# Window attention, then row attention: another order of three engines where the first stage hands over to the second, and a bank of its own for the last row

## What was changed

In TensorE's list, `project_h(0)` moves ahead of chunk 15's `transpose_o`, `project_fg(1)` behind it, and `gate_scores(0)` ahead of chunk 15's `project`. ScalarE moves g of row 0 before it loads the sigmoid table, and makes the first gates before it moves g of row 1. VectorE moves h of row 0 ahead of f of row 1 and does the last residual add ahead of f of row 2. The f and g of row 1 lie in a bank that they share with row 3. The last row accumulates in the banks of the queries and h, its transposition waits for the last `move_h`; its copy is split between VectorE and ScalarE, and its store between the queues of SP and ScalarE. In the second loop `transpose_residual` goes ahead of the last `gate_scores`.

```diff
-        h_bank, gate_bank, y_bank = qk_bank, s_bank, pt_bank
-        gn_bank = ((qk_bank[:, 0], o0_bank), (o0_bank, o1_bank))
+        h_bank, gate_bank = qk_bank, s_bank
+        gn_bank = ((qk_bank[:, 0], o0_bank), (o0_bank, o0_bank))
         def fg_bank(i):
-            return qk_bank[:, i] if i < 2 else o_bank[i % 2]
+            return o_bank[(i + 1) % 2] if i else qk_bank[:, 0]
+        def y_bank(i):
+            return pt_bank if i < CHUNKS - 1 else qk_bank
...
                 sp.wait_ge(y_ready, i + 1)
-                for dram, sbuf in pieces(out_rows, y_out[u], i // ROWS, i % ROWS):
+                if i == CHUNKS - 1:
+                    sp.wait_ge(y_last, 1)
+                for dram, sbuf in pieces(out_rows, y_out[u], i // ROWS, i % ROWS, (0, 1) if i < CHUNKS - 1 else (0,)):
                     sp.dma_start(dram, sbuf).then_inc(stored[u], 16)
...
             def project_fg(i):
                 pe.wait_ge(x1n_ready, i + 1)
-                if i < 2:
+                if i == 0:
                     pe.wait_ge(v_moved, 2 * (CHUNKS - 1))
+                elif i == 1:
+                    pe.wait_ge(o_ready, 2 * CHUNKS - 1)
                 elif i == 2:
-                    pe.wait_ge(o_ready, 2 * CHUNKS - 1)
-                elif i == 3:
                     pe.wait_ge(ot_moved, CHUNKS)
-                elif i >= 4:
+                else:
                     pe.wait_ge(g_moved, G_PARTS * (i - 1))
...
             def project_h(i):
...
-                    pe.wait_ge(g_moved, 2 * G_PARTS)
+                    pe.wait_ge(g_moved, G_PARTS)
...
             def transpose_residual(i):
-                if i:
+                if i == 0:
+                    pe.wait_ge(x1_done, X1_PARTS * CHUNKS)
+                elif i < CHUNKS - 1:
                     pe.wait_ge(y_ready, i)
                 else:
-                    pe.wait_ge(x1_done, X1_PARTS * CHUNKS)
+                    pe.wait_ge(h_moved, CHUNKS)
...
             transpose_o(i - 1)
-            project_fg(1)
             weigh_values(i, 0)
             pe.wait_ge(ot_moved, i)
             weigh_values(i, 1)
             project(i - 1)
+            project_h(0)
             transpose_o(i)
+            project_fg(1)
+            gate_scores(0)
+            project(i)
             project_fg(2)
-            project_h(0)
-            project(i)
-            gate_scores(0)
             for i in range(CHUNKS):
...
+                transpose_residual(i)
                 if i == CHUNKS - 2:
                     pe.wait_ge(gate_ready, i + 1)
                     gate_scores(i + 1)
-                transpose_residual(i)
                 gate_values(i)
...
             move_o(i - 1)
-            act.preload_act_table(ACT.Sigmoid)
             act.wait_ge(g_cleared, UNROLL)
             move_g(0)
+            act.preload_act_table(ACT.Sigmoid)
             move_o(i)
+            gates(0)
             move_g(1)
-            gates(0)
             move_g(2)
...
+            i = CHUNKS - 1
+            act.wait_ge(y_done, i + 1)
+            act.wait_ge(stored[i % Y_BUFS], sum(transfers(k % ROWS) for k in range(i % Y_BUFS, i, Y_BUFS)))
+            act.activation(y_out[i % Y_BUFS][:].rearrange("s (p q) b c -> s q p (b c)", q=2)[:, 1],
+                           y_bank(i)[:, 1, 0:T // 2].rearrange("s (p x) -> s p x", p=2), ACT.Identity).then_inc(y_last, 1)
+            act.wait_ge(y_last, 1)
+            act.wait_ge(y_ready, CHUNKS)
+            for dram, sbuf in pieces(out_rows, y_out[i % Y_BUFS], i // ROWS, i % ROWS, (1,)):
+                act.dma_start(dram, sbuf).then_inc(stored[i % Y_BUFS], 16)
...
             def finish(i):
...
+                q = 2 if i < CHUNKS - 1 else 1
...
             move_f(0)
             x1_statistics(i - 3)
-            move_f(1)
             normalize_o(i, 0)
             normalize_o(i, 1)
             add_residual(i - 1)
+            move_h(0)
+            move_f(1)
+            add_residual(i)
+            move_f(2)
             x1_statistics(i - 2)
-            move_f(2)
-            move_h(0)
-            add_residual(i)
```

More of the change, by code:

```diff
@@ L251, in shifted_window_then_row_attention @@
         y_done, y_ready = sem("y_done"), sem("y_ready")
+        y_last = sem("y_last")
         stored = [sem(f"stored{u}") for u in range(Y_BUFS)]
@@ L702, in transpose_residual @@
                         at = i * T + (2 * p + q) * P
-                        pe.matmul(y_bank[:, q, p * P:(p + 1) * P], image[:, at:at + P], ident[:, :], start=p == 0, stop=False,
+                        pe.matmul(y_bank(i)[:, q, p * P:(p + 1) * P], image[:, at:at + P], ident[:, :], start=p == 0, stop=False,
                                   is_transpose=True, skip_group_check=True)
@@ L715, in gate_values @@
                                 at = p * P + b * C
-                                last = pe.matmul(y_bank[s * W:(s + 1) * W, q, at:at + C], gate_t[i % 2][rows, p, s, b],
+                                last = pe.matmul(y_bank(i)[s * W:(s + 1) * W, q, at:at + C], gate_t[i % 2][rows, p, s, b],
                                                  h_tok[i % 2][rows, s, p, b], start=False, stop=p == 1 and b == 1,
@@ L1047, in finish @@
                     dve.wait_ge(stored[i % Y_BUFS], sum(transfers(k % ROWS) for k in range(i % Y_BUFS, i, Y_BUFS)))
-                dve.tensor_copy(y_out[i % Y_BUFS][:].rearrange("s (p q) b c -> s q p (b c)", q=2),
-                                y_bank[:, :, 0:T // 2].rearrange("s q (p x) -> s q p x", p=2)).then_inc(y_ready, 1)
+                q = 2 if i < CHUNKS - 1 else 1
+                dve.tensor_copy(y_out[i % Y_BUFS][:].rearrange("s (p q) b c -> s q p (b c)", q=2)[:, 0:q],
+                                y_bank(i)[:, 0:q, 0:T // 2].rearrange("s q (p x) -> s q p x", p=2)).then_inc(y_ready, 1)
             i = CHUNKS - 1
```

## What the kernel has to compute

```python
def _L0_conv_ref(x, ...):                    # shifted 8x8 windows, two heads
    ...
    sim = jnp.where(mask, -jnp.inf, q @ k * scale + rel_pos)
    out = softmax(sim) @ v                   # then W_out, b_out, rolled back
def _L1_conv_ref(x, Wf, bf, Wg, bg, Wh, bh): # gates within an image row
    f, g, h = x @ Wf + bf, x @ Wg + bg, x @ Wh + bh
    return jnp.einsum('bhij,bhjo->bhio', sigmoid(f @ g.T), h)
x = x + _L0_conv_ref(_gn(x), ...)            # x: (4, 64, 64, 64) f32
x = x + _L1_conv_ref(_gn(x), ...)            # _gn: group norm, 32 groups of 2 channels
```

## The kernel as it stood

| | |
|---|---|
| timed runs | 178.94, 175.17, 178.89 us (median 178.89) |
| profiled execution | 175.0 us, its span 173.3 us |
| busy share of the span | TensorE 90%, VectorE 78%, ScalarE 65%, GpSimd 52% |
| granted TensorE clock | 0.999 of full speed |
| TensorE busy, 120 to 125 us | 2.80 of 5.00 us |
| TensorE busy, 140 to 165 us | 25.00 of 25.00 us |
| pace of the second loop: gate scores on the chain of waits | at 136.63 and 139.33 us, 2.70 us apart |

### Its profile

One profiled execution on the slowest core, in us unless ns is written; L12 is line 12 of the kernel. 1 busy time (PEld: TensorE's weight loads), 2 busy tenths in 40 slices (PEclk: granted clock), 3 DMA queues, 4 the chain that ended last, 5 costly groups with the idle time before them and its releaser, 6 DMA issues.

```text
span 173.3 us, 8329 instructions
## 1 busy us (share of the span) xinstructions
PE 156.7 (90%) x3632; PEld 119.7 (69%) x3632; DVE 134.4 (78%) x306; ACT 112.5 (65%) x194; POOL 90.4 (52%) x171
## 2 busy tenths in 40 slices
PE   4777999999999999999999999998399999999971
PEld 4666686777778677776776776775278687777850
DVE  0447998899999789879777997999389877777731
ACT  2443889789788688877978786659524664645530
POOL 8998725763676874477447568652131643230000
PEclk9999999999999999999999999999999999999999
DMA  6996960000000000000000000000003444343424
GB/s 137 211 171 144 229 138 12 12 10 0 4 4 4 4 0 4 4 0 4 6 4 4 0 4 4 4 0 4 0 18 92 97 112 101 91 114 91 113 67 121
DMA packets 35765, 9.26 MB, mean 53 GB/s; under 512 B 35696, under 2 KB 35696, under 8 KB 35728
## 3 DMA queue, kind: packets, MB, share of 16 engines
q1 hardware_dynamic: 33296, 8.08, 20.9%
q10 hardware_dynamic: 2112, 0.52, 1.6%
q0 software_dynamic: 320, 0.12, 0.7%
HBM read 4.52 MB, written 4.19 MB: 50 GB/s over the span
## 4 chain that ended last, share of the span: by engine, by line
PE 60%; DVE 18%; SPq 5%; ACT 5%; POOL 4%; issue 3%; DMA 2%; DVEq 0%; POOLq 0%
PE s_bank L520 8%; PE pt_bank L553 7%; PE qk_bank L497 7%; PE o_bank L571 6%; SPq L292 5%; PE pt_bank L716 5%; PE pt_bank L703 5%; PE o_bank L660 4%; PE s_bank L690 4%; PE qk_bank L676 4%; PE s_bank L540 3%; DVE scores_s L943 3%; PE pt_bank L598 3%; PE o_bank L582 2%; DVE row_max L948 2%
## 5 line engine op out<-in xcount | busy, mean ns | idle before, releaser
L430 POOL TENSOR_TENSOR scores_s<-scores_s,row_max 128x512 f32<-128x512 f32 x32 | 32.7, 1042 | 34.0 <-DVE row_max L948 34.0
L943 DVE TENSOR_TENSOR scores_s<-s_bank,score_bias 128x512 f32<-128x512 f32 x32 | 20.7, 686 | 9.4 <-PE s_bank L520 9.2
L810 ACT ACTIVATE probs_t<-pt_bank 128x512 f32<-128x512 f32 x32 | 18.9, 596 | 7.9 <-PE pt_bank L553 7.9
L423 POOL TENSOR_SCALAR x1n<-image,rstd,shift 128x512 f32<-128x512 f32 x16 | 12.2, 768 | 21.9 <-PE qk_bank L676 21.8
L856 ACT ACTIVATE g_bd<-o_bank,bias_fg 32x256 f32<-32x256 f32 x28 | 13.1, 466 | 16.2 <-DVE f_bd L980 15.9
L795 ACT ACTIVATE k_bd<-qk_bank,bias_k_bd,head_mask 128x512 f32<-128x512 f32 x30 | 23.4, 782 | 0.0
L571 PEld LDWEIGHTS o_bank<-v_bd,probs_t 128*64 128x64 f32 x512 | 17.6, 137 | 8.0 <-issue 7.5
L571 PE MATMUL o_bank<-v_bd,probs_t 128*64 128x66 f32 x512 | 21.8, 228 | 0.0
L553 PE MATMUL pt_bank<-ident,scores_s 128*128 128x128 f32 x128 | 20.5, 285 | 0.6 <-POOL scores_s L430 0.6
L948 DVE TENSOR_REDUCE row_max<-scores_s 128x8 f32<-128x512 f32 x32 | 20.4, 676 | 0.0
L553 PEld LDWEIGHTS pt_bank<-ident,scores_s 128*128 128x128 f32 x128 | 13.6, 140 | 8.1 <-POOL scores_s L430 5.1
(11 more groups left out here) (116 smaller groups left out, 294.4 us busy)
## 6 DMA issues: line engine op xcount, KB each, us to landing
out_dram<-y_out SPq DMA_DIRECT2D x28, 128.0 KB, 2.4
x_in<-in_x_dram SPq DMA_DIRECT2D x24, 128.0 KB, 3.2
x_in<-in_x_dram ACTq DMA_DIRECT2D x4, 128.0 KB, 4.3
x_in<-in_x_dram SPq DMA_DIRECT2D x8, 64.0 KB, 2.5
out_dram<-y_out SPq DMA_DIRECT2D x8, 64.0 KB, 1.7
rel_run<-in_L_conv_rel_pos_dram POOLq DMA_DIRECT2D x4, 28.2 KB, 5.5
bias_qkv<-in_L_conv_b_qkv_dram POOLq DMA_DIRECT2D x6, 0.2 KB, 2.6
w_qkv_bd<-in_L_conv_W_qkv_dram SPq DMA_DIRECT2D x2, 48.0 KB, 2.9
```

What stands on the lines that cost most here:

```text
L430: pool.tensor_tensor(p, p, row_max[i % 2][:, half].unsqueeze(2).to_broadcast([P, NW, Q]), ALU.subtract).then_inc(s_shifted, 1)
L810: act.activation(probs_t[i % 2][:, half].rearrange("p t q -> p (t q)"), pt_bank[:, half], ACT.Exp).then_inc(exp_done, 1)
L943: dve.tensor_tensor(scores_s[i % 2][:, half].rearrange("p (t2 w) k -> p t2 (w k)", t2=2), s_bank[:, half].rearrange("p (t2 x) -> p t2 x", ...
```

## Timing with the edit

The edit saved 2.5% of the run time.

The changed kernel took 172.19 us, the median of four runs (171.57 to 173.02), against 177.39 us (175.17 to 178.94) for four runs of the kernel before: a ratio of 0.9748, with a 95% interval of 0.9704 to 0.9793. It is faster by about 2.5%. The ratio leaves disturbed executions out and so is not the quotient of the medians. The profiled executions took 175.0 us before and 171.57 us after, with spans of 173.3 and 169.8 us; TensorE's granted clock was 1.0 of full speed after and 0.999 before, so between these two the clock explains nothing. The timed ratio is another matter: the changed kernel's four runs were granted 0.996 to 1.0, runs of the kernel before that count in the ratios of the experiments 0.984 to 1.0 (for those in this ratio no clock is listed).

A forecast was written before the change was run, and what follows sets the result against it. The prediction saw TensorE idling between the last attention scores and first gate values, and waits at the end. Gains of 2.4 us in front and 1.9 us at the end sum to 4.3 us, giving 171.0 us, range 169.3 to 175.2.

The forecast's parts named there:

- The first channel projection at 119.6 us and the last residual add near 122.4 us: Between the loops: with row 1's projection in another bank, these start at 119.6 and near 122.4 us, from 122.65 and 125.61.
- VectorE hands part of the 3.2 us back, 2.4 us stay: First rows after the hand-over: two moves and a statistics pass of 0.7 us each press on VectorE; 2.4 of 3.2 us kept.
- 1.45 us at the end from the order (0.4 and 0.8) and the split copy (0.25): End: row 14's transposition fills idle time (0.4 us), the last row's skips the copy wait (0.8), two engines halve the copy (0.25).
- 0.4 us from issuing the last store on two queues: At the end: two queues issue the last store, where one issue takes 0.47 us; a gain of 0.4 us.
- The sum: Whole kernel: 2.4 us kept at the front and 1.9 us at the end make 4.3 us.
- Counting from the lower level: Whole kernel: timed runs at 175.17 to 178.94 us, profiled one at 175.0; counting from the lower level gives 171.0 us.
- The strongest way to the other side: VectorE limits the first rows, the front gains nothing, ScalarE's copy and store come later: 176 us; slower given 0.05.

## Looking back

### Why the prediction was right, and where a step missed

The forecast was 171.0 us (169.3 to 175.2), 4.3 us below the lower level of the runs before (175.17 less 4.3 is 170.9, and 175.0 less 4.3 is 170.7); the kernel took 172.19 us, ratio 0.9748.

**The main cause is the reordered hand-over between the two loops.** From the last score transposition to the gate scores of the fourth row the time fell from 17.26 to 14.54 us, 2.72 us, and with that part alone it fell the same (14.55 us; the kernel took 173.52 us, ratio 0.9811). That is about two thirds of the 4.04 us which the pieces that follow the code add up to. Within it, the first channel projection no longer waits for the move of the second row, which stood behind a table load. Putting the table load back ahead of the first move cost 1.29 us; putting the first channel projection and the first gate scores back to their old places in TensorE's list, with the new banks, cost 1.65 us. Together they exceed 2.72 us, so the two overlap. What the freed bank and VectorE's new order are worth by themselves is not shown, as neither was tried alone. With the f and g projection of the second row in its old place, the freed bank could not be tried: the projection would wait for a value that TensorE makes only later in its list.

Point by point:

- *The first channel projection at 119.6 us and the last residual add near 122.4 us.* Right: 119.46 and 122.40 us, against 122.65 and 125.61 before.
- *VectorE hands part of the 3.2 us back, 2.4 us stay.* The mechanism was right, the size too large: 0.8 us were to come back, 0.44 us did (3.16 us at the first channel projection, once the executions are aligned, against 2.72 us at the fourth row's gate scores). The chain of waits after the change shows it on VectorE from 122.80 us on, in moves, statistics and copies, with one turn through TensorE:

```profile
122.80 0.60 DVE image L987 x2
123.40 0.66 DVE f_bd L1000
124.06 0.60 DVE stats L992
124.66 0.60 DVE h_tok L1060
125.26 0.14 issue
125.39 0.69 PE qk_bank L684 x32
...
127.95 0.69 DVE y_out L1069
128.64 0.61 DVE stats L992
```

  Before, VectorE stood idle for 2.75 us ahead of the moves that lead up to the last residual add:

```profile
124.34 0.75 DVE L980 SCALAR_TENSOR_TENSOR f_bd<-o_bank,bias_fg,batch_mask 128x512 f32<-128x512 f32 x1 [2.75 <-PE s_bank L690]
```

  Now it is idle for 0.30 us ahead of the last residual add (122.40 us) and for 0.26 us at most from there to the fourth row's gate scores, and a still earlier projection can gain little (argued, not run) unless work is taken from VectorE.
- *1.45 us at the end from the order (0.4 and 0.8) and the split copy (0.25).* Right in kind: from the gate scores of the last row but one to the end of the last copy it was 6.21 us and is 4.43, so 1.78 us: 0.57 by the earlier transposition of the last row but one (its gate values start 163.88 − 161.79 = 2.09 us behind its gate scores, before 166.63 − 163.97 = 2.66), 0.93 by the last row's own bank (its gate values start 1.16 us behind those, before 2.09), 0.28 by the split copy (1.18 us from there to its end, before 1.46). The two starts before, those after being 163.88 and 165.04 us:

```profile
166.63 0.69 PE L716 MATMUL pt_bank<-h_tok,gate_t 64*64 64x64 f32 x32
...
168.72 0.69 PE L716 MATMUL pt_bank<-h_tok,gate_t 64*64 64x64 f32 x32
```

- *0.4 us from issuing the last store on two queues.* This step failed. From the last copy to the end it takes 3.58 us, not 3.12: 0.46 us were lost where 0.4 were forecast as gain. The prediction counted issue time, but the bytes set the end. With the last row on one queue again the time was the same (172.1 us; 3.52 us from the last copy). Without the store of the row before, that stretch was 3.09 us: the rows now finish so close together that the last row's transfers stand behind its predecessor's. So of the 1.78 us that the copies came earlier, a quarter never reached the end.
- *The sum.* The pieces that follow the code give 2.72 + 1.78 − 0.46 = 4.04 us where 4.3 were forecast: the front was better by 0.3 and the copies by 0.3, the store worse by 0.86. That the total came within 0.3 us is in part luck, as errors of opposite sign met.
- *Counting from the lower level.* The loop between these pieces, from the gate scores of the fourth row to those of the last but one, has the same order on TensorE in all kernels profiled and took 30.82 us in the profiled execution of before and 31.16 to 32.00 us in seven others. The execution at 175.0 us had the shortest of all, so it was too low a level to count from, and 171.0 us too low a point. The short loop seems to be chance: with the new end alone, whose code in this loop is that of the kernel before, it took 32.00 us, the longest of all. The timed ratio, 2.5%, is larger than 4.04 of 175 us (2.3%), but part of it may be the lower clock granted in some runs of the kernel before: at 0.996 or more the medians of the spans are 2.0% apart.

The strongest way to the other side, that VectorE eats the head start and ScalarE's store comes late, did not occur as a whole: VectorE took 0.44 of 3.16 us, and the store took 0.46 us back.

### What to carry to other kernels

A table load between two producers is free only where nothing waits behind it: move what another engine waits for ahead of it, and bring forward its consumer in that engine's list as well, since leaving either undone cost over 1 us here. When the end is pulled in, look at what the last two stores will share: here an issue split over two queues gained nothing, as half a row's transfer (about 0.65 us, half of the 1.3 us measured for two) outlasts the 0.42 us between two issues of one queue. Compare kernels by pieces between events that all have; a span hides a gain of 1.3 us behind a stretch that scatters by 1.2 us.

### What the runs showed of the hardware that was not expected

TensorE's steady loop scatters by 1.2 us from execution to execution at a granted clock of 0.999 to 1.0 in these profiles (30.82 to 32.00 us for the same list of matmuls; both ends of the range come from kernels with the same code there). Some of it is stops inside a group, at the same place: the channel projection of the last row but one broke after 25 of its 32 matmuls in the changed kernel and in all six experiments, for 0.07 to 0.34 us, and not in the kernel before. In the chain of waits after:

```profile
159.22 0.39 PE qk_bank L684 x25
159.61 0.22 issue
159.83 0.34 PE qk_bank L684 x7
```

The page after has a queue that brings instructions, with packets, MB and share:

```profile
q8 instruction: 29, 0.48, 1.2%
```

The Trainium skill's page "Runtime: NRT & Kernel Launch", section "Instruction fetch mechanics", states that an engine's instructions come in blocks of 256 by its own DMA queue and that crossing a block is mostly hidden. As an estimate by that size, TensorE's 3632 matmuls and 3632 loads make 28.4 blocks, against 29 packets here, and a fixed place would fit a block's edge. That these stops are fetches is not shown. In all eight traces the last packet of that queue starts 2.50 to 2.55 us ahead of this place, in the kernel before too, which does not stop there, and none lies between; no run moved the edge or took the stores away from it.

A table load written ahead of its use cost 1.29 us on the path and 1.28 us on ScalarE: the move behind it started 0.02 us after its end. The Trainium skill's page "ScalarE: Activation LUTs", section "What ACT_TABLE_LOAD costs", states about 1283 ns for the load and 1380 ns more for a drain, for every switch to a different set. The load agrees; the drain is not in these traces, neither ahead of the load (it starts 0.02 us after the move before it) nor behind it, so here the measured 1.28 us decides.
